# First layer of a feature-crossing tower: six chunks of 128 rows and one stacked chunk of 36

## The edit

The six whole chunks have 128 rows (39 + 39 + 39 + 11), and the pairs that are left, two shifts of 18 fields, make a seventh chunk of 36 rows in a tile of its own. From the second group on, this chunk's high part, again its high part, and its low part lie under each other on 108 partitions, against weights stacked as high, low, high; one pass replaces three. Two transfers from SBUF to SBUF make the stack, four transfers fill the 36 rows, and the stores write four copies in place of three. GpSimd makes chunk 6 one phase earlier and chunk 5 one later. The `x0r` transfers wait for the `gram` matmul of one slot each, where they waited for all four.

```diff
-PER_CHUNK = 3
-CHUNKS = -(-SHIFTS // PER_CHUNK)
-PAIR_ROWS = PER_CHUNK * FIELDS
-SHIFT_PARTS = ((0, 2), (2, 4), (4, CHUNKS))
-SHIFT_DMAS = PER_CHUNK + len(SHIFT_PARTS)
+WHOLE = 6
+CHUNKS = WHOLE + 1
+COPIES = 128 // FIELDS
+BLOCKS = tuple((i * FIELDS, min((i + 1) * FIELDS, 128), -WHOLE * i % FIELDS) for i in range(COPIES + 1))
+REST_SHIFTS = 2
+REST_RANGES = ((13, 21), (32, 42))
...
+REST = REST_SHIFTS * sum(b - a for a, b in REST_RANGES)
+REST_FIRST = SHIFTS - REST_SHIFTS
+SHIFT_PARTS = ((0, 2), (2, 4), (4, WHOLE))
+SHIFT_DMAS = len(BLOCKS) + len(SHIFT_PARTS)
+REST_DMAS = 2 * len(REST_RANGES)
...
-STORED_ROWS = FIELDS * PER_CHUNK + 2 * LANES
-STORES = PER_CHUNK + 2
+EXTRA_TAKES = 4
+STORED_ROWS = FIELDS * COPIES + EXTRA_TAKES * LANES
+STORES = COPIES + 2
 AHEAD = 3
-TAKES_IN_PHASE = ((0, 1, 2), (3, 4, 5), (6, 7), (8, 9))
-PRODUCTS_IN_PHASE = ((0, 1), (2, 3), (4, 5), (6,))
+TAKES_IN_PHASE = ((0, 1), (2, 3, 4, 5), (6, 7), (8, 9))
+PRODUCTS_IN_PHASE = ((0, 1), (2, 3), (4, 6), (5,))
...
 def chunk_rows(k):
-    return len(range(k, SHIFTS, CHUNKS)) * FIELDS
+    return 128 if k < WHOLE else REST
...
+        def rest_dma(eng, g):
+            for lane, a, b in REST_LANES:
+                lanes = slice(lane, lane + REST_SHIFTS * (b - a))
+                for side, first, step in ((0, a, 0), (1, a + REST_FIRST, GROUP_COLS)):
+                    eng.dma_start(rest[lanes, side, :],
+                                  bass.AP(tensor=rows.tensor, offset=rows[g, first:first + 1, :].offset,
+                                          ap=[[step, REST_SHIFTS], [GROUP_COLS, b - a], [1, GROUP_COLS]])
+                                  ).then_inc(rest_in, 16)
...
-            def x0r_group(t, g):
-                n = t * GROUPS + g
-                if not (isinstance(n, int) and n < 2):
-                    sp.wait_ge(gram_made, (n - 1) * SLOTS_G)
-                for j in range(SLOTS_G):
+            def rest_group(t, g):
+                n = t * GROUPS + g
+                if isinstance(n, int) and n == 1:
+                    sp.wait_ge(pairs_used, CHUNKS)
+                else:
+                    sp.wait_ge(pairs_low, (n - 1) * SPLIT)
+                rest_dma(sp, g)
+
+            def stack_group(t, g):
+                n = t * GROUPS + g
+                sp.wait_ge(pairs_high, n * SPLIT)
+                sp.dma_start(pairs_h[REST:2 * REST, SPLIT - 1, :].bitcast(F32), pairs_h[0:REST, SPLIT - 1, :].bitcast(F32)
+                             ).then_inc(stacked_in, 16)
+                sp.wait_ge(pairs_low, n * SPLIT)
+                sp.dma_start(pairs_h[2 * REST:3 * REST, SPLIT - 1, :].bitcast(F32), pairs_l[0:REST, SPLIT - 1, :].bitcast(F32)
+                             ).then_inc(stacked_in, 16)
+
+            def x0r_slots(t, g, slots):
+                n = t * GROUPS + g
+                for j in slots:
+                    if not (isinstance(n, int) and n < 2):
+                        sp.wait_ge(gram_made, (n - 2) * SLOTS_G + j + 1)
                     sp.dma_start(x0r[:, g % 2, j, 0:FIELDS],
                                  rows[g, 0:FIELDS, j * ROWS:(j + 1) * ROWS].rearrange("f r -> r f"),
...
+            def side_rows(t, g, left):
+                x0r_slots(t, g, (0, 1, 2))
+                stack_group(t, g)
+                if left:
+                    rest_group(*((t, g + 1) if g + 1 < GROUPS else (t + 1, 0)))
+                x0r_slots(t, g, (3,))
...
                     store_group(t, g)
                     shift_group(t, g)
+                    if first and g == 1:
+                        rest_group(t, g)
                     if g:
                         if not first or g > 1:
-                            x0r_group(t, g - 1)
+                            side_rows(t, g - 1, True)
...
+                elif o == WHOLE:
+                    pe.wait_ge(stacked_in, n * 2 * 16)
+                    mm = nc.tensor.matmul(x1_ps[:], W0h[0:3 * REST, SPLIT - 1, :], pairs_h[0:3 * REST, SPLIT - 1, :],
+                                          start=first, stop=last)
```

More of the change, by code:

```diff
@@ L31 @@
 SHIFTS = (FIELDS + 1) // 2
-PER_CHUNK = 3
-CHUNKS = -(-SHIFTS // PER_CHUNK)
-PAIR_ROWS = PER_CHUNK * FIELDS
-PLACES = CHUNKS + 1
-SHIFT_PARTS = ((0, 2), (2, 4), (4, CHUNKS))
-SHIFT_DMAS = PER_CHUNK + len(SHIFT_PARTS)
+WHOLE = 6
+CHUNKS = WHOLE + 1
+PLACES = WHOLE + 1
+COPIES = 128 // FIELDS
+BLOCKS = tuple((i * FIELDS, min((i + 1) * FIELDS, 128), -WHOLE * i % FIELDS) for i in range(COPIES + 1))
+REST_SHIFTS = 2
+REST_RANGES = ((13, 21), (32, 42))
+REST_LANES = tuple((REST_SHIFTS * sum(d - c for c, d in REST_RANGES[:r]), a, b) for r, (a, b) in enumerate(REST_RANGES))
+REST = REST_SHIFTS * sum(b - a for a, b in REST_RANGES)
[3 more added lines that the diff above has]
+REST_DMAS = 2 * len(REST_RANGES)
 UNITS = -(-FIELDS // 4)
@@ L50 @@
 LAST_LANES = (FIELDS - (TAKES - 1) * LANES) * GROUP_B
-STORED_ROWS = FIELDS * PER_CHUNK + 2 * LANES
-STORES = PER_CHUNK + 2
+EXTRA_TAKES = 4
+STORED_ROWS = FIELDS * COPIES + EXTRA_TAKES * LANES
+STORES = COPIES + 2
 AHEAD = 3
-TAKES_IN_PHASE = ((0, 1, 2), (3, 4, 5), (6, 7), (8, 9))
-PRODUCTS_IN_PHASE = ((0, 1), (2, 3), (4, 5), (6,))
+TAKES_IN_PHASE = ((0, 1), (2, 3, 4, 5), (6, 7), (8, 9))
+PRODUCTS_IN_PHASE = ((0, 1), (2, 3), (4, 6), (5,))
+PRODUCT_ORDER = tuple(o for phase in PRODUCTS_IN_PHASE for o in phase)
 FIRST_LAYER_AT_FIRST = {1: {4: 0, 6: 1, 8: 2}, 2: {0: 3, 1: 4, 2: 5, 4: 6}}
@@ L81, in chunk_rows, with chunk_pairs @@
 def chunk_rows(k):
-    return len(range(k, SHIFTS, CHUNKS)) * FIELDS
+    return 128 if k < WHOLE else REST
+def chunk_pairs():
+    pairs = {}
+    for k in range(WHOLE):
+        for a, b, start in BLOCKS:
+            for p in range(a, b):
+                pairs[p, k] = ((start + p - a) % FIELDS, (p + k) % FIELDS)
+    for lane, a, b in REST_LANES:
+        for c in range(REST_SHIFTS):
+            for f in range(a, b):
+                pairs[lane + c * (b - a) + f - a, WHOLE] = (f % FIELDS, (f + REST_FIRST + c) % FIELDS)
+    return pairs
 def cin_tower(nc, ids, bases, tables, ident, block_mask, w0a, w0b, w1, w2, dense_t, wt1, wt1d, bt1, wt2, bt2, wt3, out):
@@ L108, in cin_tower @@
         x1l = sb("x1l", [128, 2, GROUP_COLS], F32R)
-        W0h = sb("W0h", [PAIR_ROWS, SPLIT, CROSS], F32R)
-        W0l = sb("W0l", [PAIR_ROWS, SPLIT, CROSS], F32R)
+        W0h = sb("W0h", [128, SPLIT, CROSS], F32R)
+        W0l = sb("W0l", [128, SPLIT, CROSS], F32R)
         pairs_h = sb("pairs_h", [128, SPLIT, GROUP_COLS], F32R)
         pairs_l = sb("pairs_l", [128, SPLIT, GROUP_COLS], F32R)
-        W0 = sb("W0", [PAIR_ROWS, CHUNKS, CROSS])
+        W0 = sb("W0", [128, CHUNKS, CROSS])
         eye = sb("eye", [128, 128])
@@ L124, in cin_tower @@
         rows = nc.dram_tensor("rows", (GROUPS, STORED_ROWS, GROUP_COLS), F32).ap()
-        with nc.sbuf_tensor("shifted", [128, 2, PLACES, GROUP_COLS], F32) as shifted:
-            pass
+        with nc.sbuf_tensor("moved", [128, 2 * PLACES + 2, GROUP_COLS], F32) as moved:
+            shifted = moved[:, 0:2 * PLACES, :].rearrange("p (a k) n -> p a k n", a=2)
+            rest = moved[0:REST, 2 * PLACES:2 * PLACES + 2, :]
         WT1h = sb("WT1h", [128, 3, HID1], F32R)
@@ L163, in cin_tower @@
         SPLIT_LOW_AT = ((12, 3), (12, 4), (13, 3), (13, 4), (14, 2), (14, 3), (14, 4), (15, 2))
-        w0_a = shifted[0:PAIR_ROWS, 0, 0:CHUNKS, 0:CROSS]
-        w0_b = shifted[0:PAIR_ROWS, 1, 0:CHUNKS, 0:CROSS]
+        w0_a = shifted[0:128, 0, 0:CHUNKS, 0:CROSS]
+        w0_b = shifted[0:128, 1, 0:CHUNKS, 0:CROSS]
         ring = [bank(f"ring{i}") for i in range(RING)]
@@ L187, in cin_tower @@
         first_base_in = sem("first_base_in")
+        rest_in = sem("rest_in")
+        stacked_in = sem("stacked_in")
         first_shifted_in = [sem(f"first_shifted_in{k}") for k in range(len(SHIFT_PARTS))]
@@ L228, in product_made, with product_parts @@
         def product_made(n, o):
-            if isinstance(n, int) and n * CHUNKS + o < BY_VECTOR:
-                return first_products, n * CHUNKS + o + 1
-            return products_made, n * CHUNKS + o + 1 - BY_VECTOR
+            if isinstance(n, int) and n == 0:
+                return first_products, o + 1
+            before = o if isinstance(n, int) and n == 1 else PRODUCT_ORDER.index(o)
+            return products_made, (n - 1) * CHUNKS + before + 1
+        def product_parts(g, o):
+            if o == WHOLE:
+                return rest[:, 0, :], rest[:, 1, :]
+            return shifted[:, g % 2, 0, :], shifted[:, g % 2, o + 1, :]
         def group_in(t, g):
@@ L258, in base_dma, with chunks_dma @@
         def base_dma(eng, g, i, signal):
-            start = -CHUNKS * i % FIELDS
-            eng.dma_start(shifted[i * FIELDS:(i + 1) * FIELDS, g % 2, 0, :], rows[g, start:start + FIELDS, :]
-                          ).then_inc(signal, 16)
[L263 to L267, removed]
+            a, b, start = BLOCKS[i]
```

(99 more changed lines are left out.)

## The program it belongs to

```python
# e: 1024 x 39 x 16, rows gathered from 39 tables
def _L0_rec_ref(inputs, f0, f1, f2):          # inputs = e
    x0 = xk = inputs
    outs = []
    for W in [f0, f1, f2]:                    # 39*39 x 128, 128*39 x 128, 128*39 x 128
        b, f, d = x0.shape
        g = xk.shape[1]
        z = jnp.einsum('bfd,bgd->bfgd', x0, xk).reshape(b, f * g, d)
        xk = jnp.einsum('bpd,pm->bmd', z, W)
        outs.append(xk)
    return jnp.sum(jnp.concatenate(outs, axis=1), axis=-1)
h = jnp.concatenate([z, dense_ctx], axis=1)   # z: the result above
h = jnp.maximum(h @ W_top1 + b_top1, 0.0)
h = jnp.maximum(h @ W_top2 + b_top2, 0.0)
y = h @ W_top3
```

## Baseline

| | before |
|---|---|
| time, median of 3 | 1290.36 us |
| the profiled execution | 1288.41 us |
| its span | 1286.6 us |
| TensorE (PE) busy | 1247.6 us, 97% |
| VectorE (DVE) busy | 1019.2 us, 79% |
| ScalarE (ACT) busy | 1009.6 us, 78% |
| GpSimd (POOL) busy | 921.7 us, 72% |
| SyncE's DMA queue (q1) | 772452 packets, 79.80 MB, 48.3% of 16 engines |
| granted TensorE clock, mean | 0.996 |

### Profiler output for the unedited kernel

One profiled execution on the slowest core, in us unless ns is written; L12 is line 12 of the kernel. 1 busy time (PEld: TensorE's weight loads), 2 busy tenths in 40 slices (PEclk: granted clock), 3 DMA queues, 4 the chain that ended last, 5 costly groups with the idle time before them and its releaser, 6 DMA issues. The chain is left out here.

```text
span 1286.6 us, 21096 instructions
## 1 busy us (share of the span) xinstructions
PE 1247.6 (97%) x5624; PEld 985.3 (77%) x5624; DVE 1019.2 (79%) x769; ACT 1009.6 (78%) x3636; POOL 921.7 (72%) x962
## 2 busy tenths in 40 slices
PE   6887999999999999999999999999999999999998
PEld 6566777877787777877787777877778777877777
DVE  2576887788968888788877988788887898688991
ACT  2576887798868888788878889788887888788951
POOL 7787788768787787768887688868787688852200
PEclk9999999999999999999999999999999999999999
DMA  6636655455564555545554555545554546542300
GB/s 186 139 14 110 108 73 73 72 72 48 44 68 64 72 72 73 72 22 61 66 73 71 71 72 57 40 53 72 72 73 71 72 22 64 66 70 3 42 17 1
DMA packets 782919, 83.35 MB, mean 65 GB/s; under 512 B 760698, under 2 KB 767200, under 8 KB 782592
## 3 DMA queue, kind: packets, MB, share of 16 engines
q1 hardware_dynamic: 772452, 79.80, 48.3%
q0 software_dynamic: 10240, 2.58, 2.0%
q10 hardware_dynamic: 156, 0.24, 0.1%
HBM read 74.37 MB, written 8.20 MB: 64 GB/s over the span
## 5 line engine op out<-in xcount | busy, mean ns | idle before, releaser
L524 ACT ACTIVATE scaled<-ring,x0r 128x128 f32<-128x128 f32 x3456 | 961.1, 448 | 206.8 <-PE ring L804 182.5
L676 DVE TENSOR_REDUCE x<-scaled 128x64 f32<-128x2560 f32 x256 | 718.9, 2809 | 0.1
L800 PE MATMUL ring<-W1h,x1h 128*128 128x512 f32 (+1 forms) x1280 | 569.9, 445 | 16.5 <-ACT scaled L524 7.6
L804 PE MATMUL ring<-W1h,x1l 128*128 128x512 f32 (+1 forms) x1280 | 496.2, 388 | 0.0
L801 PE MATMUL ring<-W1l,x1h 128*128 128x512 f32 (+1 forms) x1280 | 494.8, 387 | 0.0
L659 DVE TENSOR_TENSOR scaled<-ring,x0r 128x512 f32<-128x512 f32 x384 | 263.3, 686 | 212.1 <-PE ring L804 197.5
L380 POOL DMA_INDIRECT emb<-in_tables,idx x320 | 310.6, 971 | 79.9 <-issue 74.4
L800 PEld LDWEIGHTS ring<-W1h,x1h 128*128 128x128 f32 x1280 | 241.3, 189 | 102.6 <-ACT scaled L524 21.5
L389 POOL TENSOR_TENSOR shifted<-shifted 117x512 f32<-117x512 f32 (+1 forms) x217 | 281.0, 1296 | 23.8 <-DMA shifted<-rows 22.4
L801 PEld LDWEIGHTS ring<-W1l,x1h 128*128 128x128 f32 x1280 | 241.9, 189 | 60.2 <-issue 20.7
L804 PEld LDWEIGHTS ring<-W1h,x1l 128*128 128x128 f32 x1280 | 240.6, 188 | 50.0 <-DVE x1l L639 0.4
(11 more groups left out here) (75 smaller groups left out, 418.7 us busy)
## 6 DMA issues: line engine op xcount, KB each, us to landing
shifted<-rows SPq DMA_DIRECT2D x64, 468.0 KB
shifted<-rows SPq DMA_DIRECT2D x32, 702.0 KB
shifted<-rows SPq DMA_DIRECT2D x93, 78.0 KB
rows<-emb SPq DMA_DIRECT2D x96, 72.0 KB
emb<-in_tables,idx POOLq DMA_INDIRECT x320
W<-in_w SPq DMA_DIRECT2D x2, 2496.0 KB, 12.6
x0r<-rows SPq DMA_DIRECT2D x124, 19.5 KB, 12.3
WT_raw<-in_wt SPq DMA_DIRECT2D x1, 768.0 KB, 10.5
```

What stands on the lines that cost most here:

```text
L524: last = nc.scalar.activation(scaled[:, i % 2, pair, :, j2], ring[u % RING][:, (f - a) * CROSS:(f - a + 1) * CROSS], ACT.Copy, scale=x0r[: ...
L676: nc.vector.tensor_reduce(x2[:, i % X2_RING, cols], scaled[:, i % 2, :, cols, :].rearrange("p q m j -> p m q j"), AX.XY, ALU.add).then_inc ...
L800: nc.tensor.matmul(dst, x1h[:, g % 2, c], W1h[:, w], start=True, stop=False)
L804: nc.tensor.matmul(dst, x1l[:, g % 2, c], W1h[:, w], start=False, stop=True).then_inc(unit_made, 1)
```

## Measured

The edit cost 0.92% of the run time.

The changed kernel takes 1302.78 us (median; 1301.11 to 1303.26) against 1290.21 us (1289.68 to 1292.35) for the kernel before in the same series: a ratio of 1.0092 [1.0074, 1.0109], 0.9% slower. The time lies inside the stated range, on the other side of the forecast.

The account below looks back on a forecast made before the run. TensorE was taken to set the time: 1290.4 us, less 14.4 for saved passes, plus 6 for stalls and 1.5 for the first group, gave 1283.5, taken as 1282 us; range 1273 to 1308.

Parts of the forecast that it names:

- The saving per group: TensorE's seventh chunk: one pass in place of three, 2 x 0.23 us in each of 31 groups, 14.4 us.
- That the stack would be late: Stacking transfers behind three x0r transfers on SyncE's queue would land some 6 us after TensorE wants them.
- the queue would then run ahead: SyncE's waits for gram slots (208 us) and gathers (222 us) let it pass TensorE after few stalls, about 6 us.
- A term of the queue: Added stores, base transfers, 36-row transfers and stacking transfers on SyncE's queue: an estimated 2 us per group.
- every 0.46 us comes off the end: TensorE sets the time, so the whole 14.4 us saved on its passes was subtracted from 1290.4 us.
- The first group: With more to store and load, the first group was to cost 1 to 2 us; 1.5 in the sum.
- the forecast's sum: 1290.4 - 14.4 + 6 + 1.5 = 1283.5 us, taken as 1282 since slack may hide part of the 6.
- The strongest counter-case: SyncE's round (34 to 36 us plus 2) exceeds TensorE's; stack late every group, about 1320 us; slower overall 0.27.
- TensorE's new round: TensorE's time per group after the change, put at 36.5 us, against which SyncE's queue round was compared.

## Afterwards

### Why the forecast of a gain was wrong

**The main cause.** The two transfers that stack the 36 rows stand behind three `x0r` transfers in SyncE's queue and reach TensorE too late. TensorE idles 32.1 us ahead of the stacked pass, 24.7 us of it in the first three stacked groups (13.7, 3.9 and 7.2 us). Three runs show it (ratios to the kernel before): with the stack on ScalarE's queue the ratio fell from 1.0092 to 1.0017; with no stacking transfers it was 0.9997; with `x0r`, and so the stack, made later still, it rose to 1.2434 and the idle time to 262.8 us.

**The saving per group was right.** Two passes fewer were put at 0.46 us per group; from the `gram` start to the next unit the traces show 1.24 us before and 0.78 us after. In 31 groups that is 14.3 us (14.4 in the forecast).

**That the stack would be late was foreseen; that the queue would then run ahead was the step that failed.** The stack was put some 6 us late, and the queue was said to move ahead of TensorE after a few stalls, about 6 us in all. The first stack was 13.7 us late, and the stalls of the first three stacked groups alone are 24.7 us (the kernel before has a wait of 6.5 us for ScalarE ahead of the third, which the changed kernel does not have). The argument was that SyncE waits long for gram slots and gathers, so it had slack. The rows do not bear that out. SyncE's next three rounds of stores begin at 89.1, 125.2 and 163.9 us in the changed kernel, at 89.5, 125.7 and 163.4 us when the first two stacked groups were spared the stack, and at 90.3, 126.6 and 165.3 us in the kernel before: the queue kept its times whether TensorE stood still or not. With the first two groups spared, TensorE reached chunk 6 at 64.7 and 107.3 us in place of 77.7 and 118.4, and then waited 14.6 us for the third, until 161.5 us (161.9 in the changed kernel): the queue had gained nothing on it in two groups, and the time was 1.0081 of that before. What sets the length of its round is read from the traces and not tested by a run: the gathers that the stores wait for are GpSimd's, over the whole span GpSimd waits 114.7 us for `x0r`, and `x0r` is SyncE's, so a part of the wait for gathers would be the queue's own round and not slack. What TensorE lost in the first groups it did not get back: the lag of 14.3 us at group 2 was still 12.9 us at group 31.

**A term of the queue was too small as well.** The added transfers were put at 2 us per group on SyncE's queue. In the first tile the issues of the stack take 4.9 and 0.75 us and those of the 36 rows 2.5 us, 8.2 us in all; the fourth `x0r` issue, now behind short transfers, takes 0.4 us in place of about 5.0 (the median before), so some 3.6 us are added.

Each of the three long waits has a second price. The granted clock was 0.62 over the 13.8 us of the first stall and 0.50, the lower of its two levels (1.2 GHz), in the 3.1 us behind it, where passes start every 0.43 us in place of 0.23; then it was 1.00 again. Seven passes ran at that distance behind the first wait, eight behind the second and ten behind the third, about 1.4, 1.6 and 2 us. The kernel before pays the like once, behind its wait of 6.5 us.

**The second step that failed is that every 0.46 us comes off the end.** Of 12.4 us between groups 4 and 31, 1.7 came off: in 19 groups without a wait for the stack the lag fell by 8.2 us, 0.43 each, and in the 8 with one it rose by 6.5. Between 200 and 1200 us 7.4 us went to small stack waits (0.2 to 1.9 us) and 4.3 us to waits for VectorE to free a bank of the ring, at most 0.3 us at a time, where the kernel before had one such wait in that stretch. Even with no stack at all the ratio was 0.9997: there VectorE took 6.6 us between 200 and 1200 us, and ScalarE 4.7 us at the starts of four tiles, the place where the wait by slot alone, put into the kernel before, also made ScalarE late. In that run the lag fell by 7.9 us in 23 of the same 27 groups, mostly by 0.25 us each, and rose by 6.1 us in the four with such a start. VectorE's share of 79% hid its part. From the chunk 6 at 630 us up to 652 us it has no idle time in the kernel before either, as its timeline shows, here where one slot ends and the next begins:

```profile
637.09 0.69 DVE L659 TENSOR_TENSOR scaled<-ring,x0r 128x512 f32<-128x512 f32 x1
637.70 2.81 DVE L676 TENSOR_REDUCE x<-scaled 128x64 f32<-128x2560 f32 x1
640.42 0.68 DVE L659 TENSOR_TENSOR scaled<-ring,x0r 128x512 f32<-128x512 f32 x1
641.02 2.81 DVE L676 TENSOR_REDUCE x<-scaled 128x64 f32<-128x2560 f32 x1
643.75 0.68 DVE L659 TENSOR_TENSOR scaled<-ring,x0r 128x512 f32<-128x512 f32 x1
```

Each of these starts as the one before it ends. TensorE was made faster just ahead of a stretch in which VectorE was already full.

**The first group** was put at 1 to 2 us more; its last step before the tile starts, the copy of `x1`, begins at 40.4 us against 38.0, so 2.4 us.

**That the time lies in the range** (1273 to 1308 us) comes from the width of the range: the forecast's sum was 1283.5 us, and the kernel took 1302.8.

**The strongest counter-case** named the right place, the late stack, but with the wrong shape: a queue whose round exceeds TensorE's by 1 us in every group, about 1320 us. The loss came once, at the start. Its 36.5 us for TensorE's new round was a little low: the round was 37.2 us before on the mean of groups 4 to 31, so 36.7 with the saving, and it became 37.1.

The Trainium skill, "DMA: Bandwidth & Descriptors", section "Issuing engines are not separate DMA queues", says that transfers of the scalar, sync and gpsimd engines end on the same 16 DMA engines and interleave. The trace agrees: even from ScalarE's queue the first stack, issued at 64.1 and 65.0 us, let TensorE go on only at 71.8 us, a wait of 6.3 us; SyncE's queue, with `x0r` under way, took 55.6% of the DMA engines' time from 64 to 73 us.

**What stays open.** The wait by slot alone, in the kernel before, costs 1.1%, nearly all of it where ScalarE idles 3.3 to 5.5 us at the start of a tile in place of 1.0 to 1.3. In one such start packets of the instruction queue move at 651 and 654 us, while SyncE's transfers take 82% and 57% of the DMA engines' time, where in the kernel before they move at 643 and 645 us, at 27% and 53%; that ScalarE waits for its instructions is possible from this, but not shown, and no run tests it. Nor does a run separate the wait by slot from the smaller losses at starts of tiles that remain once the stack is in time. What the longer stores and the 36-row loads cost by themselves was not isolated either.

### What to carry to other kernels

Ask of each wait of a queue whether it would shrink if the queue fell behind: a wait for a gather that another engine starts at a fixed place in its own round is no slack, and here the time lost at the start was not made up in 27 groups. A transfer of a few microseconds that the busiest engine needs should not stand behind long ones in an in-order queue; moving it forward on the same queue made the others wait for its data here. Before taking passes from the busiest engine, look at the slots where they are taken: if a second engine is without a gap there, a part of the saving stops at that engine.

### What the runs showed of the hardware

- Three rounded passes with 36 rows of weights took 0.27 us longer than with 78, from the `gram` start to the next unit (1.51 against 1.24 us): the first starts 0.63 us after the `gram` matmul in place of 0.29, the second follows after 0.33 us in place of 0.48, and the unit comes 0.32 us after the last pass in place of 0.24. The Trainium skill, "TensorEngine Tiling (Array Packing)", section "Key Properties", says that changing the tiling mode drains TensorE, and its section "When to Use Tiling" puts row tiling at 64 rows or fewer; the longer edges agree with that, but no run here changes the mode by itself.
- SyncE's issue of a 72 KB transfer between SBUF places takes 0.75 us, and 4.9 us for another of that size right behind three `x0r` transfers; from ScalarE's queue the issue of this one took 0.85 us. So a queue with long transfers under way held the engine that issues, too.
